# The order of VectorE's work in a quarter window of the attention layers: rotation between the two maxima, additions and reciprocals behind them

## Chip, cores and metric

One NeuronCore of a Trainium2 chip runs the whole program; the other cores are idle. The metric is device time in microseconds (us), median of three runs.

## The reference

A stack of four residual layers over `x` of shape (4, 1024, 256), each on a layer norm of its input: attention a, a feed-forward layer with GELU (256 to 1024 to 256), attention b, and the same feed-forward layer again.

```python
x = x + attn_a(layernorm(x))     # 16 heads of 64, softmax(q k^T * scale) v, output projection
x = x + ffn(layernorm(x))
x = x + attn_b(layernorm(x))     # down- and up-projections, rotary q and k, softmax, w_out, its own residual
x = x + ffn(layernorm(x))

# rotary embedding of attention b, over even and odd features e, o:
rot = stack([e * cos - o * sin, e * sin + o * cos])
```

Attention a has no rotary embedding. Attention b rotates q and k before the scores; the reference's top-k indices are not part of the output.

## The kernel before

`hybrid_stack` runs `features_a`, `attention` (a), `ffn`, `attention` (b) and `ffn` one after the other. Tensors of the five parts carry the prefixes `fa_`, `a_`, `f_`, `b_`, `f_` in the profile. Matrices are float32, split where needed into a rounded half (`_h`, `hi`) and a rest (`_l`, `lo`). Every engine has its own instruction list, written out by hand, and takes it strictly from the top; semaphores (`wait_ge`, `then_inc`) join the lists.

Both attention layers are the same function, `attention`; `rope` is None for a. The work is cut into 64 groups: a pair of heads (32 pairs over 4 batches) by a half of the queries (512 of 1024). A body `t` of the loop has four windows `u` of one group each, and a window has four quarters `b`. Three groups overlap: in window `u` the scores and exponentials are those of group 4t+u, the row maxima those of group 4t+u+1, and the output of group 4t+u-3 is added to `x`. `n` counts the halves of q and k that are projected ahead (`project_qk`, line 683), then rotated (attention b alone) and split into `nat_h` and `nat_l`.

A quarter on TensorE (`pe_window`, line 719) is: `maxima(c)` (two matmuls into `ps_x`, line 619), eight score matmuls (lines 634, 635), `maxima(c + 1)`, then, where due, `project_v` (line 715, windows 2 and 3, quarters 0 and 2: the values of the next pairs), `project_qk` and `out_project` (line 679), then in quarters 0 and 2 `values`, 16 matmuls into `ps_o` (line 651), and in quarter 2 `row_sums` (line 665). `project_v`, `row_sums` and `out_project` share one PSUM bank, `ps_t[:, 1, :]`, so each waits for what read the bank before it:

```python
pe.wait_ge(s_x, due(t, 8, 2 * (u - 3) + 1 + n % 2))   # project_v, line 708
pe.wait_ge(s_x, due(t, 8, 2 * (u - 2)))               # row_sums, line 661
```

`s_x` counts `add_out`, two for each group: with n = 4 to 7 in (u, b) = (2,0), (2,2), (3,0), (3,2), line 708 waits for the addition of group u-3 and half b/2, which VectorE makes in the same quarter of the same window. Line 661 waits for the one of half 1, which VectorE makes in the same quarter 2.

The same quarter on VectorE (`dve_window`, line 843):

- `reduce(c)`, line 813: negated row maximum of `ps_x`; the next `maxima` waits for it (one buffer).
- in quarters 0 and 2 `add_out`, line 841: `x` plus `ps_t[:, 1, :]`; in quarter 0 the reciprocal of the row sums, line 855, which waits for two small DMAs.
- in quarters 0 and 2 of attention b `rotate_odd` (lines 820, 821: two multiplications into `turn`).
- `reduce(c + 1)`.
- `rotate_even` (lines 826, 828: multiplication by the cosine in PSUM, addition of `turn`).
- `convert_lo`, line 833, once ScalarE's `convert_hi` (line 756) has written `nat_h`.

The reciprocal goes on through SyncE's queue: `to_row` (line 925) writes it to DRAM, `spread` (line 929) reads it back over 64 partitions into `rinv`, GpSimd multiplies the output by it (line 891), and TensorE's `out_project` reads that in quarter 3. SyncE's list of a window (`sp_window`, line 942) begins with the wait for the reciprocal; behind it stand the two `to_row`, in even windows a `stack` of six copies, the two `spread`, loads of weights, and the copies of the maxima (`shift`).

Of the kernel before, what the change touches and what calls it, by code (L numbers as in the profile page):

```python
# [32 lines left out]
NGROUP = NPAIR * HALVES  # L33
# [4 lines left out]
def due(t, per_body, c):  # L38
    value = t * per_body + c
    return max(value, 0) if isinstance(value, int) else value  # L40


def live(t, per_body, c, total):

    return not isinstance(t, int) or 0 <= per_body * t + c < total


def tile_of(tensor, index, count=1):

    return tensor[:, bass.ds(index, count), :].rearrange("p a b -> p (a b)")  # L50
# [481 lines left out]
def attention(nc, name, x, scratch, rows, ahead, w_qk, w_v, w_out, zero, scale, rope):  # L532


    with ExitStack() as ctx:
# [20 lines left out]
        rq, rqi = sb("rq", [P, 2, BT]), sb("rqi", [P, 2, BT])  # L556
# [19 lines left out]
        s_r, s_rb, s_rq, s_recip = sem("s_r"), sem("s_rb"), sem("s_rq"), sem("s_recip")  # L576
        s_row, s_rinv, s_oraw, s_norm = sem("s_row"), sem("s_rinv"), sem("s_oraw"), sem("s_norm")
# [7 lines left out]
        def converted(u, b):  # L585

            return {0: 2 * u + 6, 2: 2 * u + 7}.get(b)
# [220 lines left out]
        def reduce(dve, t, c):  # L808
            g, qi, head = c // 8, (c % 8) // 2, c % 2
            dve.wait_ge(s_m, due(t, 32, c + 1))  # L810
            if c % 8 == 0:
                dve.wait_ge(s_shift, due(t, 512, 128 * (g - 1)))
            dve.reduce_max(nmax[:, g % 2, head, qi:qi + 1], ps_x[:].rearrange("p a b -> p (a b)"), AX_X,  # L813
                           negate=True).then_inc(s_red, 1)

        def rotate_odd(dve, t, n):
            cols = slice((n % 2) * BLOCK, (n % 2 + 1) * BLOCK)
            dve.wait_ge(s_unit, due(t, 8, n + 1))
            dve.wait_ge(s_turn, due(t, 32, 4 * n))
            dve.tensor_tensor(turn[0:D, :], ps_t[D:P, 0, :], sin_t[D:P, cols], ALU.mult).then_inc(s_turn, 1)  # L820
            dve.tensor_tensor(turn[D:P, :], ps_t[0:D, 0, :], sin_t[0:D, cols], ALU.mult).then_inc(s_turn, 1)

        def rotate_even(dve, t, n):
            cols = slice((n % 2) * BLOCK, (n % 2 + 1) * BLOCK)
            dve.wait_ge(s_turn, due(t, 32, 4 * n + 2))
            dve.tensor_tensor(ps_t[:, 0, :], ps_t[:, 0, :], cos_t[:, cols], ALU.mult).then_inc(s_turn, 1)
            dve.wait_ge(s_turn, due(t, 32, 4 * n + 3))
            dve.tensor_tensor(ps_t[:, 0, :], ps_t[:, 0, :], turn[:], ALU.add).then_inc(s_turn, 1)  # L828

        def convert_lo(dve, t, n):  # L830
            half, which = n % 2, (n % 4) // 2
            dve.wait_ge(s_nat_h, due(t, 8, n + 1))
            dve.scalar_tensor_tensor(nat_l[:, half, :], ps_t[:, 0, :],
                                     scale if which == 1 else 1.0, nat_h[:, half, :].bitcast(F32),
                                     ALU.mult, ALU.subtract).then_inc(s_nat_l, 1)

        def add_out(dve, t, g, half):
            dve.wait_ge(s_o, due(t, 8, 2 * g + half + 1))
            body = t + g // 4
            xs = tile_of(x, (body // (PAIRS // 2)) * KT + 4 * (g % 2) + 2 * half, 2)  # L840
            dve.tensor_tensor(xs, xs, ps_t[:, 1, :], ALU.add).then_inc(s_x, 1)

        def dve_window(dve, t, u):
            for b in range(4):
                c = 8 * (u + 1) + 2 * b + 1
                n = converted(u, b)
                converting = n is not None and live(t, 8, n, 4 * NPAIR)
                if live(t, 32, c, 8 * NGROUP):
                    reduce(dve, t, c)
                if b in (0, 2) and live(t, 4, u - 3, NGROUP):  # L850
                    add_out(dve, t, u - 3, b // 2)
                if b == 0 and live(t, 4, u - 2, NGROUP):
                    dve.wait_ge(s_rq, due(t, 128, 32 * (u - 1)))
                    dve.wait_ge(s_row, due(t, 128, 32 * (u - 2)))
                    dve.reciprocal(rqi[:], rq[:]).then_inc(s_recip, 1)
                if converting and rope is not None:
                    rotate_odd(dve, t, n)
                if live(t, 32, c + 1, 8 * NGROUP):
                    reduce(dve, t, c + 1)
                if converting and rope is not None:  # L860
                    rotate_even(dve, t, n)
                if converting:
                    convert_lo(dve, t, n)


        def split(pool, t, raw, hi, lo, s_raw, s_used, used, s_split, pair, per_body):
# [162 lines left out]
        @block.vector  # L1029
        def _(dve):  # L1030
            dve.memset(k2[0:D, :, :, :].bitcast(F32), 0.0).then_inc(s_zero, 1)
            dve.wait_ge(s_zero, 1)
            dve.memset(k2[0:1, :, :, :].bitcast(F32), 1.0).then_inc(s_init, 1)
            if rope is not None:
                dve.wait_ge(s_tab, 32)
            run(dve, dve_window)
# [31 lines left out]
def hybrid_stack(nc, x_in, wa_qk, wa_v, wa_out, wb_down, ln_affine, wb_qk, wb_v, wb_out, rope, w1, b1, w2, b2, out):  # L1068
    feat_a = nc.dram_tensor("feat_a", [B, P, 4, S], F32R).ap()
    feat_b = nc.dram_tensor("feat_b", [B, P, 4, S], F32R).ap()  # L1070
    rows_a = nc.dram_tensor("rows_a", [2, 2, BLOCK], F32).ap()
    rows_b = nc.dram_tensor("rows_b", [2, 2, BLOCK], F32).ap()
    with ExitStack() as ctx:
        feat = ctx.enter_context(nc.sbuf_tensor("feat", [P, 4, S], F32R))
        ahead_a, ahead_b = ((feat, ctx.enter_context(nc.semaphore(n))) for n in ("s_feat_a", "s_feat_b"))
        x = ctx.enter_context(nc.sbuf_tensor("x", [P, TILES, E], F32))
        ident = ctx.enter_context(nc.sbuf_tensor("ident", [P, P], F32))
        zero, eps, minus_half = (ctx.enter_context(nc.sbuf_tensor(n, [P, 1], F32))
                                 for n in ("zero", "eps", "minus_half"))
        s_id = ctx.enter_context(nc.semaphore("s_id"))  # L1080
        with nc.Block() as block:
            @block.gpsimd
            def _(pool):
                pool.memset(ident[:], 0.0).then_inc(s_id, 1)
                pool.wait_ge(s_id, 1)
                pool.affine_select(out=ident[:], in_=ident[:], compare_op=ALU.not_equal, fill=1.0, base=0,
                                   pattern=[[-1, P]], channel_multiplier=1).then_inc(s_id, 1)
                for tile, value in ((zero, 0.0), (eps, EPS), (minus_half, -0.5)):
                    pool.memset(tile[:], value).then_inc(s_id, 1)
                pool.wait_ge(s_id, 5)  # L1090

        consts = (zero, eps, minus_half)
        features_a(nc, x_in, x, ident, consts, feat_a, ahead_a)
        attention(nc, "a", x, feat_a, rows_a, ahead_a, wa_qk, wa_v, wa_out, zero, 1.0 / (D * D * H), None)
        ffn(nc, "f1", x, ident, consts, w1, b1, w2, b2, inner=(wb_down, ln_affine, feat_b, ahead_b))
        attention(nc, "b", x, feat_b, rows_b, ahead_b, wb_qk, wb_v, wb_out, zero, 1.0 / D ** 0.5, rope)
        ffn(nc, "f2", x, ident, consts, w1, b1, w2, b2, out=out)
# [55 lines left out]
```

## Time and profile before

| | |
|---|---|
| median of three runs | 3917.53 us (3916.56 to 3920.22) |
| the profiled execution, its own time | 3919.9 us |
| its span on the profile page | 3918.1 us |
| PE busy | 3663.2 us (93%) |
| DVE busy | 2277.8 us (58%) |
| ACT busy | 1688.4 us (43%) |
| POOL busy | 2615.3 us (67%) |
| mean granted TensorE clock | 0.974 of full speed |

PE is TensorE's matmuls, PEld its weight loads, DVE VectorE, ACT ScalarE, POOL GpSimd, SP SyncE, which only issues DMAs here (SPq is its queue). Attention a takes the span's stretch from about 71 to 1767 us, attention b that from about 2079 to 3703 us; a feed-forward layer stands behind each. A busy share over the whole span mixes these stages, so the stretches are asked for one by one.

### The profile page before, as it was taken

What the parts mean: (1) busy time and instruction counts of PE and PEld (TensorE: products, weight loads), DVE (VectorE), ACT (ScalarE), POOL (GpSimd) and SP (SyncE); (2) the same over time, 40 slices, a digit from 0 to 9 for tenths busy, and PEclk for the clock granted to TensorE, in tenths of its full rate; (3) what the DMA queues carried; (4) which work ended last, traced back from release to release, by engine and by line L of the source; (5) the groups of instructions that cost most, each with busy time, mean ns of one, the idle gap of its engine ahead of it and who ended that gap; (6) DMA issues with size and microseconds to landing.
All of it is one profiled execution on the core that took longest, in us unless ns stands there. A gap on an engine that the chain in (4) does not pass through costs nothing. (4 is left out here: it accounts for less than half of the span.)

```text
span 3918.1 us, 60118 instructions
## 1 busy us (share of the span) xinstructions
PE 3663.2 (93%) x16736; PEld 2362.5 (60%) x16736; DVE 2277.8 (58%) x2988; ACT 1688.4 (43%) x3212; POOL 2615.3 (67%) x1467
## 2 busy tenths in 40 slices
PE   3999999999999999987874999999999999999799
PEld 2566666666666666646763565566555556555388
DVE  5444444444444444436665777777777777777343
ACT  1344444444444444434431444444444444444354
POOL 2677777878777877773222777787787777787511
PEclk9999999999999999998986999999999999999899
DMA  5333433343344333311014345544544554544100
GB/s 192 81 83 81 108 84 77 79 96 86 86 86 102 78 86 86 78 33 37 32 54 85 80 83 104 82 82 82 105 81 85 87 104 79 86 82 86 36 17 27
DMA packets 419600, 313.68 MB, mean 80 GB/s; under 512 B 254752, under 2 KB 292512, under 8 KB 418464
## 3 DMA queue, kind: packets, MB, share of 16 engines
q1 hardware_dynamic: 414400, 291.48, 37.5%
q10 hardware_dynamic: 5088, 20.97, 1.5%
q8 instruction: 38, 0.62, 0.1%
q14 instruction: 74, 0.61, 0.1%
HBM read 88.35 MB, written 21.50 MB: 28 GB/s over the span
## 5 line engine op out<-in xcount | busy, mean ns | idle before, releaser
L886 POOL TENSOR_TENSOR a_rs<-a_rs,a_p 128x1024 f32<-128x1024 f32 x384 | 916.0, 2386 | 318.6 <-ACT a_p L796 301.8
L886 POOL TENSOR_TENSOR b_rs<-b_rs,b_p 128x1024 f32<-128x1024 f32 x384 | 916.6, 2387 | 230.3 <-ACT b_p L796 212.0
L813 DVE TENSOR_REDUCE a_nmax<-a_ps_x 128x1 fp32r<-128x1024 f32 x512 | 627.2, 1225 | 758.8 <-PE a_ps_x L619 755.1
L813 DVE TENSOR_REDUCE b_nmax<-b_ps_x 128x1 fp32r<-128x1024 f32 x512 | 626.8, 1224 | 325.6 <-PE b_ps_x L619 321.6
L796 ACT ACTIVATE a_p<-a_ps_s 128x512 f32<-128x512 f32 x1024 | 529.5, 607 | 414.3 <-PE a_ps_s L635 414.1
L796 ACT ACTIVATE b_p<-b_ps_s 128x512 f32<-128x512 f32 x1024 | 530.4, 608 | 341.3 <-PE b_ps_s L635 336.3
L651 PE MATMUL b_ps_o<-b_p,b_v 128*64 128x512 f32 x2048 | 468.4, 599 | 0.0
L651 PE MATMUL a_ps_o<-a_p,a_v 128*64 128x512 f32 x2048 | 467.7, 598 | 0.0
L634 PE MATMUL b_ps_s<-b_q,b_k 128*128 128x512 f32 x1024 | 419.0, 409 | 9.1 <-DMA b_q<-b_nmax 6.3
L634 PE MATMUL a_ps_s<-a_q,a_k 128*128 128x512 f32 x1024 | 416.1, 406 | 1.7 <-DMA a_q<-a_nmax 1.6
L635 PE MATMUL b_ps_s<-b_q,b_k 128*128 128x512 f32 x1024 | 404.4, 395 | 0.0
L635 PE MATMUL a_ps_s<-a_q,a_k 128*128 128x512 f32 x1024 | 402.0, 393 | 0.0
L619 PE MATMUL b_ps_x<-b_k,b_q 128*128 128x512 f32 x1024 | 357.1, 430 | 29.6 <-DVE b_nmax L813 17.9
L619 PE MATMUL a_ps_x<-a_k,a_q 128*128 128x512 f32 x1024 | 359.7, 433 | 12.1 <-DVE a_nmax L813 11.1
L619 PEld LDWEIGHTS b_ps_x<-b_k,b_q 128*128 128x128 f32 x1024 | 172.4, 191 | 196.4 <-issue 115.3
L651 PEld LDWEIGHTS b_ps_o<-b_p,b_v 128*64 128x64 f32 x2048 | 135.7, 137 | 252.9 <-issue 235.5
L651 PEld LDWEIGHTS a_ps_o<-a_p,a_v 128*64 128x64 f32 x2048 | 135.5, 136 | 251.7 <-issue 234.5
L619 PEld LDWEIGHTS a_ps_x<-a_k,a_q 128*128 128x128 f32 x1024 | 183.0, 190 | 149.4 <-issue 104.8
L756 ACT ACTIVATE b_nat_h<-b_ps_t 128x512 fp32r<-128x512 f32 x128 | 76.5, 598 | 439.9 <-DVE b_ps_t L828 320.1
L634 PEld LDWEIGHTS b_ps_s<-b_q,b_k 128*128 128x128 f32 x1024 | 193.4, 189 | 103.8 <-ACT b_p L796 60.0
L634 PEld LDWEIGHTS a_ps_s<-a_q,a_k 128*128 128x128 f32 x1024 | 192.0, 187 | 93.7 <-ACT a_p L796 55.5
L635 PEld LDWEIGHTS b_ps_s<-b_q,b_k 128*128 128x128 f32 x1024 | 194.1, 190 | 33.5
(166 smaller groups left out, 5720.3 us busy)
## 6 DMA issues: line engine op xcount, KB each, us to landing
a_k<-a_nat_h SPq DMA_DIRECT2D x256, 128.0 KB, 2.4
a_q<-a_nat_h SPq DMA_DIRECT2D x256, 128.0 KB, 2.4
b_k<-b_nat_h SPq DMA_DIRECT2D x256, 128.0 KB, 3.9
b_q<-b_nat_h SPq DMA_DIRECT2D x256, 128.0 KB, 3.8
a_k<-a_nat_l SPq DMA_DIRECT2D x128, 128.0 KB, 2.4
a_q<-a_nat_l SPq DMA_DIRECT2D x128, 128.0 KB, 2.4
a_rinv<-rows_a SPq DMA_DIRECT2D x128, 128.0 KB, 2.9
b_k<-b_nat_l SPq DMA_DIRECT2D x128, 128.0 KB, 4.0
```

Source lines behind the costliest of these rows:

```text
L619: mm = pe.matmul(ps_x[:, half, :], q1[:, slot, head, qi * P:(qi + 1) * P], k1[:, pair % 2, head, half * BLOCK:(half + 1) * BLOCK], start=T ...
L634: pe.matmul(ps_s[:, i % 3, :], k1[:, par, head, keys], q1[:, slot, head, :], start=True, stop=False)
L635: pe.matmul(ps_s[:, i % 3, :], k2[:, par, head, keys], q2[:, slot, head, :], start=False, stop=True).then_inc(s_s, 1)
L651: mm = pe.matmul(ps_o[rows, :], v[:, par, kt, rows], p[:, b, i, head * BLOCK:(head + 1) * BLOCK], start=kt == 0, stop=kt == KT - 1)
L756: act.activation(nat_h[:, half, :], ps_t[:, 0, :], ACT.Copy, scale=scale if which == 1 else 1.0).then_inc(s_nat_h, 1)
L796: act.activation(p[:, b, i // 2, (i % 2) * BLOCK:(i % 2 + 1) * BLOCK], ps_s[:, i % 3, :], ACT.Exp).then_inc(s_exp, 1)
L813: dve.reduce_max(nmax[:, g % 2, head, qi:qi + 1], ps_x[:].rearrange("p a b -> p (a b)"), AX_X, negate=True).then_inc(s_red, 1)
L886: pool.tensor_tensor(out, out, p[:, bb, i, :], ALU.add).then_inc(s_sum, 1)
```

## The change

In attention b VectorE makes both halves of the rotation between the two maxima of a quarter, and the addition of outputs and the reciprocal move behind the second one. In attention a both stay between the maxima, the reciprocal now ahead of the addition. No instruction is added or taken away.

```diff
                 if live(t, 32, c, 8 * NGROUP):
                     reduce(dve, t, c)
-                if b in (0, 2) and live(t, 4, u - 3, NGROUP):
-                    add_out(dve, t, u - 3, b // 2)
-                if b == 0 and live(t, 4, u - 2, NGROUP):
-                    dve.wait_ge(s_rq, due(t, 128, 32 * (u - 1)))
-                    dve.wait_ge(s_row, due(t, 128, 32 * (u - 2)))
-                    dve.reciprocal(rqi[:], rq[:]).then_inc(s_recip, 1)
+                if rope is None:
+                    finish(dve, t, u, b)
                 if converting and rope is not None:
                     rotate_odd(dve, t, n)
+                    rotate_even(dve, t, n)
                 if live(t, 32, c + 1, 8 * NGROUP):
                     reduce(dve, t, c + 1)
-                if converting and rope is not None:
-                    rotate_even(dve, t, n)
+                if rope is not None:
+                    finish(dve, t, u, b)
                 if converting:
                     convert_lo(dve, t, n)
+
+        def finish(dve, t, u, b):
+
+            if b == 0 and live(t, 4, u - 2, NGROUP):
+                dve.wait_ge(s_rq, due(t, 128, 32 * (u - 1)))
+                dve.wait_ge(s_row, due(t, 128, 32 * (u - 2)))
+                dve.reciprocal(rqi[:], rq[:]).then_inc(s_recip, 1)
+            if b in (0, 2) and live(t, 4, u - 3, NGROUP):
+                add_out(dve, t, u - 3, b // 2)
```

The list of VectorE in attention b, quarter 0 of a window, before (L841 is `add_out`, L855 the reciprocal, L820 and L821 the odd half of the rotation, L826 and L828 the even half):

```order
L813 TENSOR_REDUCE b_nmax<-b_ps_x 128x1 x3
L841 TENSOR_TENSOR x<-x,b_ps_t 128x512
L855 RECIPROCAL b_rqi<-b_rq 128x8
L820 TENSOR_TENSOR b_turn<-b_ps_t,b_sin_t 64x512
L821 TENSOR_TENSOR b_turn<-b_ps_t,b_sin_t 64x512
L813 TENSOR_REDUCE b_nmax<-b_ps_x 128x1
L826 TENSOR_TENSOR b_ps_t<-b_ps_t,b_cos_t 128x512
L828 TENSOR_TENSOR b_ps_t<-b_ps_t,b_turn 128x512
L833 SCALAR_TENSOR_TENSOR b_nat_l<-b_ps_t,b_nat_h 128x512
```

The first row holds the last maxima of the quarters before and the first one of this quarter. The same place of the changed kernel (L867 is the reciprocal):

```order
L813 TENSOR_REDUCE b_nmax<-b_ps_x 128x1 x3
L820 TENSOR_TENSOR b_turn<-b_ps_t,b_sin_t 64x512
L821 TENSOR_TENSOR b_turn<-b_ps_t,b_sin_t 64x512
L826 TENSOR_TENSOR b_ps_t<-b_ps_t,b_cos_t 128x512
L828 TENSOR_TENSOR b_ps_t<-b_ps_t,b_turn 128x512
L813 TENSOR_REDUCE b_nmax<-b_ps_x 128x1
L867 RECIPROCAL b_rqi<-b_rq 128x8
L841 TENSOR_TENSOR x<-x,b_ps_t 128x512
L833 SCALAR_TENSOR_TENSOR b_nat_l<-b_ps_t,b_nat_h 128x512
```

`add_out` stood directly behind the first maximum; now four instructions of the rotation, the second maximum and the reciprocal stand ahead of it. TensorE's list is the same in both kernels; in attention b, quarter 0 of window 2, it reads (with the semaphores that a row waits for):

```order
L619 MATMUL b_ps_x<-b_k,b_q 128x512 [waits b_s_red]
L619 MATMUL b_ps_x<-b_k,b_q 128x512
L706 ISA [waits s_feat_b]
L708 REGISTER_ALU [waits b_s_v,b_s_wv]
L715 MATMUL b_ps_t<-b_wv_h,feat 128x256 [waits b_s_rb,b_s_x]
L715 MATMUL b_ps_t<-b_wv_h,feat 128x256
L715 MATMUL b_ps_t<-b_wv_l,feat 128x256
L715 MATMUL b_ps_t<-b_wv_h,feat 128x256 x2
L715 MATMUL b_ps_t<-b_wv_l,feat 128x256
L651 MATMUL b_ps_o<-b_p,b_v 64x512 [waits b_s_v,b_s_exp]
```

The first row is `maxima(c + 1)`, which releases VectorE's second maximum; `project_v`, which waits for `add_out` (`b_s_x`), and the values behind it stand where they stood.

## Rows read from the trace of the kernel before

**Rows 1.** Windows, attention b: us; PE, PEld, DVE, ACT, POOL busy; PEclk; DMA; GB/s.
```profile
2176.00:3590.00 1414.00, 1395.57 (x6067) 833.70 (x6063) 1034.19 (x1221) 663.59 (x1300) 1106.73 (x611) 1.00 0.50 87
```

**Rows 2.** Line 715 in the same stretch: duration min/median/max in ns, first and last start.
```profile
L715 PE MATMUL b_ps_t<-b_wv_h,feat x240: 276/282/286, 2185.9 to 3580.9; 128*128 128x256 f32 x120
```

**Rows 3.** Timeline of DVE, quarters 0 and 2 of a window 3: start, us.
```profile
2600.42 0.68 DVE L841 TENSOR_TENSOR x<-x,b_ps_t 128x512 f32 x1
2601.02 0.20 DVE L855 RECIPROCAL b_rqi<-b_rq 128x8 f32<-128x8 f32 x1
2601.24 0.69 DVE L820 TENSOR_TENSOR b_turn<-b_ps_t,b_sin_t 64x512 f32<-64x512 f32 x1
...
2602.68 1.23 DVE L813 TENSOR_REDUCE b_nmax<-b_ps_x 128x1 fp32r<-128x1024 f32 x1
2603.83 0.69 DVE L826 TENSOR_TENSOR b_ps_t<-b_ps_t,b_cos_t 128x512 f32<-128x512 f32 x1
...
2612.17 0.68 DVE L841 TENSOR_TENSOR x<-x,b_ps_t 128x512 f32 x1
```

**Rows 4.** Timeline of PE over the same two quarters.
```profile
2601.43 0.40 PE L715 MATMUL b_ps_t<-b_wv_h,feat 128*128 128x256 f32 x2
...
2602.24 3.65 PE L651 MATMUL b_ps_o<-b_p,b_v 128*64 128x512 f32 x16
2605.82 0.73 PE L619 MATMUL b_ps_x<-b_k,b_q 128*128 128x512 f32 x2
...
2613.18 0.40 PE L715 MATMUL b_ps_t<-b_wv_h,feat 128*128 128x256 f32 x2
```

**Rows 5.** Timelines of DVE and PE, quarter 1 of a window 1.
```profile
2654.29 1.22 DVE L813 TENSOR_REDUCE b_nmax<-b_ps_x 128x1 fp32r<-128x1024 f32 x1
...
2655.56 0.73 PE L619 MATMUL b_ps_x<-b_k,b_q 128*128 128x512 f32 x2
```

**Rows 6.** Timelines of DVE and PE, quarter 2 of the same window 1.
```profile
2659.51 0.68 DVE L841 TENSOR_TENSOR x<-x,b_ps_t 128x512 f32 x1
...
2664.11 1.03 PE L665 MATMUL b_ps_t<-b_rs,b_ones 128*64 128x512 f32 x4
```

**Rows 7.** SP queue and POOL in that window 1, and the page's DMA landing.
```profile
2650.10 1.08 SPq L925 DMA_DIRECT2D rows_b<-b_rqi  x2
2653.46 1.12 SPq L929 DMA_DIRECT2D b_rinv<-rows_b  x2
...
2661.16 1.27 POOL L891 TENSOR_TENSOR b_o<-b_o,b_rinv 128x512 f32<-128x512 f32 x1
...
b_rinv<-rows_b SPq DMA_DIRECT2D x128, 128.0 KB, 3.2
```

**Rows 8.** Feed-forward layer, 1820 to 2040 us: PE's group of transposes, idle before it.
```profile
L130 PE MATMUL f_pt<-ident,f_h 128*128 128x128 f32 x96 | 16.7, 332 | 27.6 <-DVE f_h L108 27.6
```

**Rows 9.** Windows view, 5 us behind each of that group's seven stalls.
```profile
1831.75:1836.75 5.00, 5.00 (x25) 4.58 (x26) 2.44 (x4) 3.60 (x6) 0.00 (x0) 0.69 0.00 0
1865.24:1870.24 5.00, 5.00 (x24) 4.47 (x25) 2.37 (x4) 3.44 (x6) 0.00 (x0) 0.66 0.00 2
1898.89:1903.89 5.00, 5.00 (x24) 4.42 (x25) 2.37 (x4) 3.60 (x6) 0.00 (x0) 0.66 0.00 0
1932.49:1937.49 5.00, 5.00 (x19) 4.43 (x20) 2.37 (x4) 3.03 (x5) 0.00 (x0) 0.53 0.00 0
1966.72:1971.72 5.00, 5.00 (x19) 4.42 (x20) 2.37 (x4) 3.03 (x5) 0.00 (x0) 0.54 0.00 0
2000.72:2005.72 5.00, 5.00 (x24) 4.52 (x25) 2.70 (x5) 3.80 (x6) 0.00 (x0) 0.66 0.01 3
2032.37:2037.37 5.00, 5.00 (x24) 4.47 (x25) 2.44 (x4) 3.45 (x6) 0.00 (x0) 0.66 0.00 0
```

**Rows 10.** Timeline of PE in attention b, score matmuls at half clock.
```profile
3232.10 0.63 PE L634 MATMUL b_ps_s<-b_q,b_k 128*128 128x512 f32 x1
3232.53 0.63 PE L635 MATMUL b_ps_s<-b_q,b_k 128*128 128x512 f32 x1
```

## The prediction

> **What bounds the kernel now.** I read the windows view by stage first, since a share over the whole span mixes attention and feed-forward. In the steady stretch of attention b TensorE is busy for 1395.57 of 1414.00 us at a granted clock of 1.00, with VectorE at 1034 and POOL at 1107 us [rows 1]. The reader is to see that TensorE sets the time there, that only 18.4 us of it are idle, and that every microsecond for which TensorE's list stands still is a microsecond of the kernel. So the question is not how VectorE's work packs, but which result TensorE asks for next, and whether it comes later.
>
> The second view is the two timelines, VectorE's and TensorE's, over the same quarters. In quarter 0 `add_out` starts at 2600.42, takes 0.68 and ends at 2601.10; TensorE starts `project_v` at 2601.43 [rows 3, 4]. In quarter 2 it is 2612.17, hence 2612.85, against 2613.18. The margin is 0.33 us both times, and no wait shows. But line 708 makes `project_v` wait for exactly that addition: the count it asks for is the one that this quarter's `add_out` makes true. VectorE stands behind TensorE's second maximum by now, and TensorE behind VectorE's addition a third of a microsecond later. Such a dependency does not show in any list of waits as long as it is met.
>
> **The change part by part.** *The addition, quarter 2.* What followed the first maximum at 2612.17 was the addition; now the rotation follows. Its odd half takes 1.44 us (start 2601.24 to the next start, 2602.68), the even half has two instructions of the same size (0.69) and is taken at 1.44 too; the maximum takes 1.15 from start to start (2602.68 to 2603.83); all [rows 3]. So the addition starts at 2612.17 + 1.44 + 1.44 + 1.15 = 2616.20 and ends 0.68 later, at 2616.88. From VectorE's end to TensorE's start lie 0.05 us where TensorE does wait: a maximum started at 2654.29 and took 1.22, the matmul began at 2655.56 [rows 5]. `project_v` starts at 2616.93 instead of 2613.18: a stall of **3.75 us**. The second maximum is no wait in this chain, because TensorE gives the matmuls for it ahead of `project_v`.
>
> *The addition, quarter 0.* The same from 2600.42, and the reciprocal stands ahead of the addition, 0.22 from start to start [rows 3]: 2600.42 + 2.88 + 1.15 + 0.22 + 0.68 + 0.05 = 2605.40 against 2601.43, **3.97 us**.
>
> *How often.* 240 matmuls of the first kind on line 715, four to a call, are 60 calls in the stretch [rows 2]: windows 2 and 3, quarters 0 and 2, of 15 bodies. The two of the first body's window 2 have no addition to wait for, which leaves 29 of each kind: 29 x (3.97 + 3.75) = **223.9 us**. TensorE has nothing else to do meanwhile, since the values behind `project_v` stand behind it in the list. Nothing after it makes the time good: VectorE, POOL, ACT and SP all get more time, but TensorE's matmuls stay as many and as long.
>
> *TensorE's clock.* A stall may cost a second time. The trace has seven stalls of this size, before the transposes of the feed-forward layer, together 27.6 us, 3.94 each [rows 8]. Behind all seven the granted clock was down: over the 5 us that follow it was 0.53 to 0.69 of full [rows 9], which with the two levels 1.0 and 0.5 (2.4 and 1.2 GHz) is 2 x 5 x (1 - share), added up 26.0 us, 3.71 us at half clock for each stall. At half clock matmuls of 512 columns start 0.43 us apart [rows 10], at full clock 16 of them take from 2602.24 to 2605.82, 0.224 each [rows 4]. So 1 - 0.224/0.43 = 48% of that stretch is lost, 1.78 us behind each stall, and 58 x 1.78 = **103 us**. The bounds are 0 (no fall of the clock) and the case in which all the work up to the next quarter runs at half clock: 2605.82 - 2601.43 = 4.39 us [rows 4] would take 4.39 x 0.43/0.224 = 8.43, 4.04 us lost for each, 234 in all. I take 1.78, since the seven rows are stalls of the same length on the same engine, followed at once by matmuls as here.
>
> The Trainium skill ("TensorE: Matmul & The Clock Gate", section "HAM oscillation") has a kernel that pays for such pauses behind each of its 32 bursts, and counts the loss as half of the time at the lower clock. By that the term would be 58 x 3.71/2 = 108 us instead of 103; the rows' 48% is the measured one, and it is what I use.
>
> *The row sums.* In windows 0 and 1 there is no `project_v`, but `row_sums` of quarter 2 waits for that quarter's addition (line 661). From 2659.51, where the addition started, it now ends at 2659.51 + 2.88 + 1.15 + 0.68 = 2664.22, and 0.05 later is 2664.27, against a start at 2664.11 [rows 6]: 0.16 us, 29 times with the last body's share, **4.6 us**.
>
> *The reciprocal.* It starts 2.88 + 1.15 - 0.68 = some 3.4 us later, and SP's list begins its window with it. In window 1 SP issued `to_row` at 2650.10 and the first `spread` at 2653.46, and POOL multiplied at 2661.16 without a wait [rows 7]. I shift the queue by at most 3.4: the second `spread`, issued some 0.6 after the first, lands 3.2 later [rows 7], 2653.46 + 0.6 + 3.4 + 3.2 = 2660.7, still ahead of 2661.16. Behind the wait on SP stand `spread`, loads of weights and the copies of the maxima; these wait for a maximum of quarter 2 anyway. In even windows SP comes to `to_row` later still, behind the twelve copies left from the window before. Cost taken: 0. If that cover were gone, POOL's multiplication and then `out_project` would be late by up to 3.4 us a window; in the windows with `project_v` the stalls add more cover than that.
>
> *The rotation done earlier.* `convert_hi` and `convert_lo` no longer end the quarter late. What that can give back is bounded by TensorE's idle time, 18.4 us [rows 1], of which the maxima are only a part. Taken: 0.
>
> *Attention a.* Reciprocal ahead of addition moves the addition by 0.22, inside the same margin, by b's rows 0.33 less 0.05 of signalling: 0. At most 0.1 in some 29 places, 3 us.
>
> **The sum.** 3919.9 of the profiled execution + 223.9 + 4.6 + 103 = 4251; the median of the runs is 2.4 lower, so I forecast **4250 us**, 8.5% slower.
>
> **The rivals.** *The clock holds.* The stalls come, but TensorE keeps 2.4 GHz: 4251 - 103 = 4148, less 2, 4146 us. For it: in attention b the clock is 1.00 to two digits over a stretch that has pauses too [rows 1]. Against it: seven of seven stalls of this length were followed by the lower clock [rows 9].
>
> *The clock stays down longer.* Behind these stalls come narrower matmuls, 128*64 [rows 4], where the feed-forward layer had 128*128; if those do not bring the clock back, the loss is 4.04 instead of 1.78 for each stall, 131 us more: 4381 us. Against it: behind all seven the clock was back at full before the 5 us were over, since every share lies above 0.5 [rows 9].
>
> *Not slower.* It decides at one place: whether the count on line 708 is reached by this quarter's addition or already by the one of the quarter before. In the second case nothing waits, and as that addition lies 11 us back, it would take a delay of that size before TensorE noticed. The price would be 4.6 us for the row sums against a gain of up to 18.4 us from the earlier conversion: 3904 to 3922 us. For it speaks only that the trace of before shows no wait on line 715; against it the count itself, two additions to a group from group 0 on, and the semaphore in TensorE's list.
>
> **How the numbers follow.** Chances: the forecast, with its own range of 4200 to 4310, 0.77; the clock holds 0.08; it stays down longer 0.12; not slower 0.03. The range runs from 4185, below the forecast's own, up to the longer case, 4385: it leaves out the first and last rival, 0.11, and the tails. 0.2%, 8 us, is about what a measurement of this kernel can tell from no change. Slower by more: 0.97, everything but the last rival, which I split into 0.02 for faster and 0.01 for the same.
>
> **What would show it.** Line 715 has idle time before it, 58 times between 3.6 and 4.1 us, about 224 us, put down to VectorE's line 841; windows 2 and 3 of attention b are some 7.7 us longer plus what the clock takes, windows 0 and 1 as long as before; VectorE's wait for ScalarE before line 833 is gone. The mean granted clock of the steady stretch falls from 1.00 to about 0.94 (58 x 3.71/2 of some 1740 us). The forecast is wrong if line 715 does not wait, if the clock stays at 1.00, or if POOL waits for `rinv` so long that `out_project` stands still in quarter 3.

## The result, and the profile after

The changed kernel took 4268.3 us in the median of five runs (4264.41 to 4271.07), against 3920.22 us for the kernel before (3916.56 to 3923.19) beside it: a ratio of 1.0889, 95% interval 1.0873 to 1.0904. The forecast was 4250 us with a range of 4185 to 4385. The profiled execution took 4271.07 us, its span is 4269.3 us and its mean granted clock 0.944.

The windows view of attention b's steady stretch (columns as in [rows 1]: us; PE, PEld, DVE, ACT, POOL busy; PEclk; DMA; GB/s):

```profile
2200.00:3960.00 1760.00, 1523.35 (x6059) 868.99 (x6057) 1039.76 (x1223) 660.49 (x1295) 1097.77 (x610) 0.92 0.40 70
```

Before, TensorE was busy for all but 18.4 us of such a stretch at clock 1.00 [rows 1]. Now it has some 237 us of idle time, and the clock is 0.92. VectorE and POOL did what they did before (1040 and 1098 us against 1034 and 1107); nothing got more work. The groups by line say where TensorE stands still (count, busy us, mean ns, idle us before it and what ended it):

```profile
L715 PE MATMUL b_ps_t<-b_wv_h,feat 128*128 128x256 f32 x236 | 72.3, 404 | 219.5 <-issue 113.2 <-DVE x L841 106.3
L665 PE MATMUL b_ps_t<-b_rs,b_ones 128*64 128x512 f32 x236 | 62.1, 604 | 4.3 <-DVE x L841 1.7
```

The first row is the group of `project_v` over the stretch: 219.5 us of idle time where there was none, half of it put down to the addition on line 841, half to "issue", where the profile names no releaser. All but one of the latter are waits of quarter 2; the timelines below show that there, too, line 715 starts directly behind the end of the addition. The second row is the group of the row sums, with 4.3 us. Also the mean of one matmul on line 715 has gone from 282 ns [rows 2, the median] to 404: these are the first matmuls behind the stall, and most of them run at the lower clock.

VectorE's timeline over quarters 0 and 2 of a window 2 of the changed kernel (start, us, what, idle time before it):

```profile
2659.66 1.23 DVE L813 TENSOR_REDUCE b_nmax<-b_ps_x 128x1 fp32r<-128x1024 f32 x1 [0.83 <-PE b_ps_x L619]
2660.91 0.69 DVE L820 TENSOR_TENSOR b_turn<-b_ps_t,b_sin_t 64x512 f32<-64x512 f32 x1
2663.82 1.23 DVE L813 TENSOR_REDUCE b_nmax<-b_ps_x 128x1 fp32r<-128x1024 f32 x1
2664.97 0.19 DVE L867 RECIPROCAL b_rqi<-b_rq 128x8 f32<-128x8 f32 x1
2665.07 0.64 DVE L841 TENSOR_TENSOR x<-x,b_ps_t 128x512 f32 x1
...
2677.06 1.22 DVE L813 TENSOR_REDUCE b_nmax<-b_ps_x 128x1 fp32r<-128x1024 f32 x1 [0.82 <-PE b_ps_x L619]
2678.32 0.69 DVE L820 TENSOR_TENSOR b_turn<-b_ps_t,b_sin_t 64x512 f32<-64x512 f32 x1
2681.22 1.23 DVE L813 TENSOR_REDUCE b_nmax<-b_ps_x 128x1 fp32r<-128x1024 f32 x1
2682.36 0.68 DVE L841 TENSOR_TENSOR x<-x,b_ps_t 128x512 f32 x1
2685.91 0.69 DVE L833 SCALAR_TENSOR_TENSOR b_nat_l<-b_ps_t,b_nat_h 128x512 fp32r<-128x512 f32 x1 [2.87 <-ACT b_nat_h L756]
```

and TensorE's over the same time, with the row sums of the window 1 ahead of it:

```profile
2649.59 3.65 PE L651 MATMUL b_ps_o<-b_p,b_v 128*64 128x512 f32 x16
2653.39 1.08 PE L665 MATMUL b_ps_t<-b_rs,b_ones 128*64 128x512 f32 x4 [0.15 <-DVE x L841]
...
2661.34 0.62 PE L619 MATMUL b_ps_x<-b_k,b_q 128*128 128x512 f32 x2
2665.76 0.51 PE L715 MATMUL b_ps_t<-b_wv_h,feat 128*128 128x256 f32 x2 [3.81 <-DVE x L841]
...
2667.05 4.88 PE L651 MATMUL b_ps_o<-b_p,b_v 128*64 128x512 f32 x16
...
2674.35 0.62 PE L619 MATMUL b_ps_x<-b_k,b_q 128*128 128x512 f32 x2
2674.82 0.63 PE L699 MATMUL b_ps_t<-feat,b_wq_h 128*128 128x512 f32 x2
...
2678.73 0.63 PE L619 MATMUL b_ps_x<-b_k,b_q 128*128 128x512 f32 x2
2683.14 0.70 PE L715 MATMUL b_ps_t<-b_wv_h,feat 128*128 128x256 f32 x2 [3.78 <-issue]
...
2684.63 4.63 PE L651 MATMUL b_ps_o<-b_p,b_v 128*64 128x512 f32 x16
...
2702.97 5.69 PE L651 MATMUL b_ps_o<-b_p,b_v 128*64 128x512 f32 x16
...
2720.77 5.33 PE L651 MATMUL b_ps_o<-b_p,b_v 128*64 128x512 f32 x16
```

The maxima take 0.47 us from start to the next start (2674.35 to 2674.82). So in quarter 0 `project_v` could have started at 2661.34 + 0.47 = 2661.81 and started at 2665.76, 0.05 behind the end of the addition (2665.07 + 0.64): 3.95 us late. In quarter 2 it is 2679.20 and 2683.14, 0.10 behind the end of the addition (2682.36 + 0.68): 3.94 us. (The idle times in brackets are 0.14 and 0.16 less, since the profile lets the matmul before end that much later than the next could start.) 58 such delays are 29 x (3.95 + 3.94) = 229 us. Behind the four stalls of this body the 16 matmuls of the values took 4.88, 4.63, 5.69 and 5.33 us, where they take 3.65 without a stall (2649.59).

The windows view of the 7 us behind each of the four stalls of that body (PEclk is the third column from the end):

```profile
2665.76:2672.76 7.00, 7.00 (x26) 3.16 (x27) 0.82 (x2) 1.26 (x3) 0.00 (x0) 0.76 1.10 160
2683.14:2690.14 7.00, 7.00 (x27) 2.97 (x27) 0.69 (x1) 1.15 (x3) 3.84 (x2) 0.76 0.00 0
2701.40:2708.40 7.00, 7.00 (x22) 2.88 (x22) 0.54 (x1) 0.00 (x0) 0.00 (x0) 0.59 0.23 66
2719.87:2726.87 7.00, 7.00 (x26) 2.46 (x26) 0.69 (x1) 1.15 (x3) 3.84 (x2) 0.76 0.00 0
```

2 x 7 x (0.24 + 0.24 + 0.41 + 0.24) = 15.8 us at 1.2 GHz, 3.96 behind each stall, where the feed-forward layer had shown 3.71 [rows 9]. The same view behind all 58 stalls gives between 0.54 and 0.78 every time, together some 232 us at 1.2 GHz, 4.00 for each. With the 48% of [rows 4, 10] that is 1.9 us for each, 111 us for 58.

### The profile page after: what moved, and what is told of

The parts are those of the page before. It is cut to its first block and busy times, and to the rows that moved or that the text cites. A ratio compares the mean times of both kernels' runs of the same rounds, so it can differ in the third digit from the quotient of the medians.

```text
span 4269.3 us, 60118 instructions
## 1 busy us (share of the span) xinstructions
PE 3794.7 (89%) x16736; PEld 2401.4 (56%) x16736; DVE 2279.3 (53%) x2988; ACT 1686.9 (40%) x3212; POOL 2606.3 (61%) x1467
## 5 line engine op out<-in xcount | busy, mean ns | idle before, releaser
L651 PE MATMUL b_ps_o<-b_p,b_v 128*64 128x512 f32 x2048 | 550.8, 687 | 0.0
L651 PEld LDWEIGHTS b_ps_o<-b_p,b_v 128*64 128x64 f32 x2048 | 155.1, 158 | 320.0 <-issue 308.4
L715 PE MATMUL b_ps_t<-b_wv_h,feat 128*128 128x256 f32 x256 | 78.3, 403 | 219.5 <-issue 113.2
```

What stands on the lines that cost most here:

```text
L651: mm = pe.matmul(ps_o[rows, :], v[:, par, kt, rows], p[:, b, i, head * BLOCK:(head + 1) * BLOCK], start=kt == 0, stop=kt == KT - 1)
L715: mm = pe.matmul(ps_t[:, 1, i * VW:(i + 1) * VW], feat[:, fb + f, kt * P:(kt + 1) * P], w[:, wb * VW:(wb + 1) * VW], start=m == 0, stop=m ...
```

## The experiments

The theory: `project_v` waits for the addition, and TensorE's standing still pulls its clock down, so that each delay is paid about one and a half times. The rivals: the reciprocal or the rotation in its new place holds something up as well; and what is lost beyond the delays is not the clock's. Ratios are to the kernel before, run on the same chip.

**One part undone: the addition back behind the first maximum.**

```diff
+                if rope is not None and b in (0, 2) and live(t, 4, u - 3, NGROUP):
+                    add_out(dve, t, u - 3, b // 2)
                 if converting and rope is not None:
                     rotate_odd(dve, t, n)
                     rotate_even(dve, t, n)
...
-            if b in (0, 2) and live(t, 4, u - 3, NGROUP):
+            if rope is None and b in (0, 2) and live(t, 4, u - 3, NGROUP):
                 add_out(dve, t, u - 3, b // 2)
```

> The changed kernel with one part undone: in attention b the addition stands again directly behind the first maximum; the rotation stays whole between the maxima and the reciprocal behind the second. Theory (project_v on TensorE waits for the addition, and the clock falls behind that wait): no idle time before line 715, clock 1.00 in attention b, and the time is that of the kernel before. The second maximum starts 1.4 us later than before and ends some 0.2 us late for the maxima of quarter 1 in windows 0 and 1, about 6 us, against 3 us given back by the earlier conversion: 3920 us, between 3912 and 3930. Rival (the later second maximum or the later reciprocal holds TensorE): well above 3950 us, with idle time before line 619 or line 679.

Measured: 3916.57 us against 3921.16, ratio 0.9991 (0.9982 to 1.0001). Its windows view of the steady stretch:

```profile
2200.00:3580.00 1380.00, 1363.41 (x5940) 818.16 (x5939) 1016.65 (x1198) 651.93 (x1272) 1084.83 (x600) 1.00 0.50 87
```

16.6 us of idle time and the clock at 1.00, as before. The rotation in one piece and the late reciprocal stand in this kernel too, so the whole 8.9% hangs on the place of one instruction of 0.68 us. How large it is depends also on what stands ahead of that instruction, as the next run shows.

**One part alone: the addition behind the second maximum, all else as before.**

```diff
-                if b in (0, 2) and live(t, 4, u - 3, NGROUP):
+                if rope is None and b in (0, 2) and live(t, 4, u - 3, NGROUP):
                     add_out(dve, t, u - 3, b // 2)
...
                     reduce(dve, t, c + 1)
+                if rope is not None and b in (0, 2) and live(t, 4, u - 3, NGROUP):
+                    add_out(dve, t, u - 3, b // 2)
                 if converting and rope is not None:
                     rotate_even(dve, t, n)
```

> The kernel before with one part of the change done: in attention b the addition alone goes behind the second maximum, ahead of the even half of the rotation. Theory: 58 delays of line 715 of 2.44 us (quarter 2) and 2.54 us (quarter 0), 144 us; nothing for the row sums. If the lower clock follows every such delay as it did in the changed kernel (4.0 us at half clock each, about 2 us lost), another 116 us: 4177 us. If the clock's fall depends on how long TensorE stands still, something between 4061 and 4177 us, with a granted clock in the steady stretch between 1.00 and 0.93. Rival (rotation and reciprocal are the cause): about 3918 us.

Measured: 4119.2 us, ratio 1.0504 (1.0485 to 1.0522). Its group on line 715 over the steady stretch:

```profile
L715 PE MATMUL b_ps_t<-b_wv_h,feat 128*128 128x256 f32 x236 | 51.0, 308 | 135.3 <-issue 69.0 <-DVE x L841 66.3
```

the windows view of its steady stretch, and that of the 5 us behind three of its stalls in a row:

```profile
2200.00:3820.00 1620.00, 1469.92 (x6092) 846.93 (x6091) 1041.92 (x1229) 664.19 (x1306) 1106.74 (x614) 0.96 0.44 77
2647.40:2652.40 5.00, 5.00 (x26) 2.09 (x26) 1.90 (x3) 1.15 (x3) 4.84 (x4) 1.00 0.03 0
2662.67:2667.67 5.00, 5.00 (x18) 2.06 (x20) 1.95 (x3) 0.60 (x1) 0.67 (x1) 0.66 0.33 70
2678.67:2683.67 5.00, 5.00 (x26) 2.09 (x26) 1.91 (x3) 1.15 (x3) 4.84 (x4) 1.00 0.03 0
```

The delays are the expected ones: 135.3 us idle and 58 x 0.14 are 143 us, of 144. The time is 198 us longer, so 55 us are left over. They go with the clock: behind these stalls of 2.3 us it fell in some cases (0.66 behind the second) and stayed at 1.00 in others (the first and the third). Over all 58 it fell behind 30, for some 103 us at 1.2 GHz, of which 48% are 50 us. The time lies between the two values given. But the length of a stall is not all that decides: of two of 2.37 us, the one that ended at 2662.67 was followed by the lower clock (the second row above), and the one that ended at 3518.58 was not (1.00).

So the addition's move alone costs 198 of the 348 us. The other 150 come about because in the changed kernel the even half of the rotation and the reciprocal stand ahead of it as well, which cost nothing where the addition is early (the run before).

**One part alone: the reciprocal behind the second maximum, all else as before.**

```diff
-                if b == 0 and live(t, 4, u - 2, NGROUP):
+                if rope is None and b == 0 and live(t, 4, u - 2, NGROUP):
...
                     reduce(dve, t, c + 1)
+                if rope is not None and b == 0 and live(t, 4, u - 2, NGROUP):
+                    dve.wait_ge(s_rq, due(t, 128, 32 * (u - 1)))
+                    dve.wait_ge(s_row, due(t, 128, 32 * (u - 2)))
+                    dve.reciprocal(rqi[:], rq[:]).then_inc(s_recip, 1)
```

> The kernel before with the reciprocal alone moved behind the second maximum in attention b; addition and rotation stay. Theory: the reciprocal's chain over SP and POOL has cover, and VectorE reaches its second maximum 0.2 us earlier: 3917 us, between 3912 and 3921. Rival (the reciprocal 1.5 to 2 us later makes POOL's multiplication and out_project late): up to 60 windows of 1.5 us, 3930 to 4000 us, with idle time before line 679.

Measured: 3920.12 us against 3921.16, ratio 0.9999 (0.9990 to 1.0009). The chain through SP and POOL has its cover for this move; in the first experiment the reciprocal comes later still, behind the whole rotation, and there, too, no time was lost.

**The stall filled.** To part the clock from the delay, TensorE gets work that changes nothing: matmuls of a tile of zeros into `ps_o`, ahead of every `project_v` that waits.

```diff
+        def fill(pe, t, u, b):
+            if b == 2:
+                pe.wait_ge(s_oraw, due(t, 4, u))
+            for i in range(FILL):
+                rows = slice(D * (i % 2), D * (i % 2 + 1))
+                pe.matmul(ps_o[rows, :], zeros[:], cos_t[:, 0:BLOCK],
+                          start=b == 2, stop=b == 2)
...
                 if n is not None and looping(t):
+                    if rope is not None and live(t, 4, u - 3, NGROUP):
+                        fill(pe, t, u, b)
                     project_v(pe, t, u, n)
```

First with FILL = 16:

> The changed kernel, with 16 matmuls of zeros (128x512, 64 columns wide) in TensorE's list ahead of each project_v that waits for an addition; they add nothing to the result and take 16 x 0.224 = 3.6 us of the 3.95 us that TensorE would stand still. Theory: the delays of line 715 stay, since the addition comes no earlier, but TensorE is at work meanwhile, the granted clock of the steady stretch stays at 1.00, and the part lost at half clock, 112 us, is gone: 4156 us, between 4140 and 4180. Rival (the 120 us beyond the delays are not the clock's but delays that follow, on POOL, ACT or SP): 4268 us as for the changed kernel, with the clock at 1.00 all the same. If the clock falls in spite of the filling: 4268 us with a clock near 0.92.

Measured: 4345.06 us, ratio 1.1086 (1.1067 to 1.1104), outside all three expectations. The filling was twice as long as meant; the group on line 726 of its profile over the steady stretch:

```profile
L726 PE MATMUL b_ps_o<-b_cos_t,b_zeros 128*64 128x512 f32 x1836 | 406.8, 595 | 0.0
```

1836 matmuls of the 58 x 32 where 58 x 16 were written: a matmul of plain float32 is carried out as two, which [rows 4] show too (16 for the 8 of two calls of `values`). So TensorE worked 406.8 us where it had stood still for 219.5: 32 x 0.224 = 7.2 us ahead of each `project_v`, longer than the delay of 3.95 itself. The clock of the stretch was 1.00, but the time holds the overlong filling and so does not give the price of the clock; the next run has FILL = 8:

> The changed kernel with 8 matmuls of zeros ahead of each project_v that waits; the profile of the run with 16 showed that each is carried out as two, so these 8 take about 3.5 us of the 3.95 us. Theory: delays of 3.95 us as in the changed kernel, 58 of them, 229 us, the row sums another 10, less 3 given back, but the clock at 1.00 in the steady stretch: 3921 + 236 = 4157 us, between 4145 and 4170. Rival (what the changed kernel loses beyond the delays, 115 us, does not come from the clock): about 4270 us.

Measured: 4161.2 us against 3921.99, ratio 1.0609 (1.0591 to 1.0626). The group on line 717, which is `project_v` in this file, over the steady stretch:

```profile
L717 PE MATMUL b_ps_t<-b_wv_h,feat 128*128 128x256 f32 x234 | 49.4, 304 | 11.7 <-DVE x L853 5.8 <-issue 5.8
```

TensorE's timeline at one quarter 0:

```profile
2666.13 0.63 PE L621 MATMUL b_ps_x<-b_k,b_q 128*128 128x512 f32 x2
2666.68 3.65 PE L726 MATMUL b_ps_o<-b_cos_t,b_zeros 128*64 128x512 f32 x16
2670.55 0.51 PE L717 MATMUL b_ps_t<-b_wv_h,feat 128*128 128x256 f32 x2 [0.21 <-DVE x L853]
```

and the windows view of that stretch:

```profile
2200.00:3850.00 1650.00, 1621.24 (x6988) 888.26 (x6987) 1039.73 (x1223) 661.03 (x1295) 1100.98 (x611) 0.99 0.43 75
```

`project_v` starts as late as in the changed kernel (2666.13 + 0.47 = 2666.60 to 2670.55, 3.95 us), only 11.7 us of its delay are left as idle time, and the clock is 0.99: behind none of these waits of 0.2 us was it below 1.00 in the 7 us that follow. The 4268.3 - 4161.2 = 107 us that are gone (the kernel before took 3920.22 beside the one and 3921.99 beside the other) are what the lower clock cost; the 239 us that stay are the delays and the row sums.

With FILL = 4, half of the delay filled:

> The same with 4 matmuls of zeros, about 1.8 us, so that TensorE stands still for some 2.0 us ahead of project_v instead of 3.8. The delays stay at 3.95 us. If the clock falls by how long TensorE stands still: hardly any fall, 4157 to 4190 us. If it falls behind every wait that holds project_v so long, whatever is filled in: 4240 to 4270 us. The run with the addition alone moved (idle 2.3 us, lower clock behind 30 of 58) lies between.

Measured: 4215.22 us, ratio 1.0747 (1.0729 to 1.0765), between the two expectations. Idle time before line 717 is 111.0 us, 1.9 for each:

```profile
L717 PE MATMUL b_ps_t<-b_wv_h,feat 128*128 128x256 f32 x236 | 53.4, 319 | 111.0 <-issue 57.2 <-DVE x L853 53.8
```

and the clock in the steady stretch, by windows, is 0.96:

```profile
2200.00:3900.00 1700.00, 1570.64 (x6498) 867.81 (x6497) 1035.24 (x1217) 659.52 (x1293) 1096.79 (x609) 0.96 0.41 72
```

The three runs have the same delays and differ in what TensorE does meanwhile. With the first taken to lose nothing by the clock, 0.2, 1.9 and 3.8 us of idle time cost 0, 54 and 107 us at the lower clock. With 1.9 us the clock fell behind 34 of the 58 stalls, for some 114 us at 1.2 GHz, of which 48% are 55. So "hardly any fall" at 2 us was wrong.

**`project_v` behind the values.** The wait stays, and stands behind 16 matmuls that need not wait for it.

```diff
                     values(pe, t, w, 2 - b)
                     values(pe, t, w, 3 - b)
+                n = v_units(u, b)
+                if n is not None and looping(t):
+                    project_v(pe, t, u, n)
```

(and the same lines taken out behind `maxima(c + 1)`.)

> The changed kernel with project_v put behind the 16 matmuls of values in TensorE's list, so that TensorE works 3.5 us while it would wait. Theory (the cost is the place of the wait in TensorE's list, not the later addition): in quarter 0 no delay; in quarter 2 project_v still waits 0.4 us and the row sums behind it wait some 0.8 us for ScalarE to empty the bank, 29 x 1.2 = 35 us; row sums of windows 0 and 1 10 us: about 3960 us, between 3925 and 3985, clock 1.00. Rival (the later addition, rotation or reciprocal holds up POOL, ACT or SP as well): above 4050 us.

Measured: 4009.28 us, ratio 1.0224 (1.0207 to 1.0241), 24 us above the range. The edit had also moved the call in attention a, which the expectation had not counted. With attention a left alone:

> The run with project_v behind values again, but in attention b alone; attention a, whose part that run had moved as well, keeps its order. The span of attention b was 1679.6 us there against 1624.1 before, so the time should be 3921 + 56 = 3977 us, between 3968 and 3988. If the rest of that run's loss came from b too: about 4009 us as there.

Measured: 3973.57 us against 3920.36, ratio 1.0135 (1.0120 to 1.0151). Where its remaining 53 us are, by line, over its steady stretch (L844 is `add_out` in this file):

```profile
L665 PE MATMUL b_ps_t<-b_rs,b_ones 128*64 128x512 f32 x232 | 62.6, 617 | 26.7 <-ACT b_v_next L770 22.6 <-DVE x L844 1.4
L715 PE MATMUL b_ps_t<-b_wv_h,feat 128*128 128x256 f32 x240 | 50.7, 304 | 11.7 <-DVE x L844 6.0 <-issue 5.6
```

VectorE's list is that of the changed kernel, but only 11.7 us are waited for; a new wait of 22.6 us has come up, that of the row sums for ScalarE, which must empty the bank first. Neither line had idle time before. The two rows make 38.4 us in about a hundred waits; with the 0.15 us by which the idle time of the changed kernel falls short of each delay, an estimate for these waits, that accounts for the 53. So of the 348 us the changed kernel loses, 295 go by moving the wait in TensorE's list, without touching VectorE.

**A version from both.** The addition late only where neither `project_v` nor the row sums wait for it, in quarter 0 of windows 0 and 1:

```diff
-                if rope is not None and b in (0, 2) and live(t, 4, u - 3, NGROUP):
+                if rope is not None and (b == 2 or b == 0 and u >= 2) and live(t, 4, u - 3, NGROUP):
                     add_out(dve, t, u - 3, b // 2)
```

(against the first experiment; `finish` makes the rest.)

> The changed kernel with the addition behind the second maximum only where no project_v and no row sums wait for it: in quarter 0 of windows 0 and 1 of attention b; everywhere else in b it stands directly behind the first maximum. Theory: no idle time before line 715 or line 665, clock 1.00; against the run with the addition back everywhere the 0.2 us in quarter 0 of windows 0 and 1 go, some 6 us less than it at best: 3912 to 3920 us, ratio to the kernel before 0.997 to 1.000. Rival (the reciprocal or the rotation costs something that the first runs did not show): 3921 us or above.

Measured: 3915.73 us against 3920.36, ratio 0.9983 (0.9974 to 0.9992). It is 4.6 us, 0.1 to 0.3%, below the kernel before; with the addition kept early where TensorE waits for it, the rest of the change has this much to give. The first experiment was 4.6 us below its own kernel before as well, so the late addition in windows 0 and 1 shows no gain of its own, where up to 6 us were expected.

## Why the prediction was right

*The place and the wait.* Right: line 715 waits 58 times and starts each time behind the addition of line 841, and TensorE has nothing else in its list. The count on line 708 was the argument, and undoing the addition alone takes all of the loss away.

*The delays: 223.9 us forecast, 229 measured.* Quarter 0 was 3.97 forecast and is 3.95; quarter 2 was 3.75 and is 3.94. That quarter 0 came out to 0.02 us is luck: prices that were off cancelled there. Behind a maximum the first instruction of the rotation starts 1.25 us after the maximum (2659.66 to 2660.91), where 1.15 was taken from an instruction that followed one in [rows 3]; the price depends on what comes behind. And the reciprocal, 0.22 in [rows 3] with the rotation behind it, pushes the addition by only 0.10 (2664.97 to 2665.07), and the addition behind it takes 0.64 instead of 0.68. Quarter 2 has no reciprocal to set against the first of these. On top of it come 0.05 at the end, since TensorE starts 0.10 behind the addition where 0.05 was taken, and 0.02 in the rotation (2678.32 to 2681.22 is 2.90, where 2.88 was taken).

*The clock: 103 us forecast, 107 measured* by the run with the stall filled. The step that carried it was to take the price from the seven stalls of another stage that had the same length. The rival that the clock holds falls by that run, and by the clock of 0.92. The longer case, in which the values would run at half clock to the end, did not come: behind the four stalls above they took 4.63 to 5.69 us instead of 3.65, and would have taken about 7. The forecast's 0.94 for the clock of the stretch was too high: behind the stalls the clock was down for some 232 us and not 58 x 3.71 = 215, and for another 19 us within the stalls, where TensorE stands still and it costs nothing; the rest lies elsewhere in the stretch and was not traced. The Trainium skill's way of counting ("TensorE: Matmul & The Clock Gate", section "HAM oscillation"), half of the time at the lower clock, would give 232/2 = 116 us by this trace, an estimate; the measured 107 is nearer to the 111 of the 48%.

*The row sums: 4.6 us forecast, about 9 here.* In the window 1 above they start 3.80 us behind the first matmul of the values (2649.59 to 2653.39), 3.49 before (2664.11 in [rows 6], behind values that start at 2660.62 in that timeline): 0.31 for each and not 0.16. Of the 0.15 more, 0.13 are the prices of quarter 2 above, the gap behind the maximum (2647.35 to 2648.61) and the rotation.

*The reciprocal: 0 forecast, 0 measured* (0.9999). *The earlier rotation: 0 taken, at most 18.4.* The first and the last experiment have it and are 4.6 us below the kernel before; that this comes from the rotation is likely, since the reciprocal alone gave nothing beyond the noise, but the rotation was not run by itself. That VectorE would no longer wait for ScalarE ahead of line 833 was wrong: in quarter 2 of the windows with `project_v` it now waits 2.87 us, since ScalarE empties the bank behind `project_v` first and does `convert_hi` after that. Over the stretch it waits 98.2 us there, 86.5 before, but in 58 places instead of 117. It holds up TensorE nowhere that the trace shows: no idle time stands before `project_qk`, and the wait of the maxima for the copies of `nat_l` is 3.4 us against 3.3 before.

*The sum.* 4250 forecast against 4268.3: 5 us of the difference are the delays, 5 the row sums, 4 the clock by the filled run; of the remaining 4, 2.7 are the kernel before itself (3917.5 in the sum, 3920.22 beside the result), and the rest is within the spread of the runs (4264 to 4271, and 3917 to 3923 before).

## What to carry over

An instruction of an engine that is not the bottleneck may be the one that the bottleneck asks for next, and, as here, no list of waits shows it as long as it comes a third of a microsecond early. Before an instruction is moved back in its list, look up in the code who waits for its semaphore and how far ahead of that it ends now. When you price a stall of TensorE, add what the clock takes behind it, from stalls of the same length elsewhere in the trace; and where the wait can't go, put work that doesn't depend on it ahead of it.

## What the runs showed that was not expected

Stalls much shorter than the seven of [rows 9] pull the clock down too: idle times of 1.9 us (4 matmuls of zeros) cost 54 us over 58 stalls, and of 2.3 us (the addition alone) 55 us, half of what 3.8 us cost. The clock fell behind 34 and 30 of the 58, where it fell behind all 58 of the long ones and behind none of those of 0.2 us. What decides for a stall of about 2 us is not shown. Filling a stall with work that is thrown away made the kernel 107 us faster than leaving it idle.

The gap between a row maximum and the next instruction on VectorE depends on that instruction: 1.15 us to the cosine's multiplication in [rows 3] and to the reciprocal in the changed kernel (2663.82 to 2664.97), 1.25 to the first instruction of the rotation, a multiplication over 64 partitions. What makes the difference was not tried.
